# Fused chunked cross-attention: two 128-token steps of scores, softmax and attention worked on as one, with a new order on every engine

## The diff under test

A "frame" of 256 tokens takes the place of two steps. One frame's scores fill both banks whole, and the two mask matmuls of a quarter become one of 512 columns. Row maximum, subtraction, exponential, row sum and reciprocal are one instruction per frame on 1024 columns in place of two on 512; GpSimd's multiplication, the transposes and the two copies that follow them stay at 512. The attention's 96 matmuls of a frame follow each other; within them the loop over the two crossings of quarter and row half (`turn`) is now inside the loop over the three products, so that eight tile places are taken in turn where four were. TensorE's order in a frame is: scores, attention of two frames before, first transposes, two Q or K projections, a V projection, second transposes, an output projection. The orders of ScalarE, VectorE and GpSimd are new as well; `probs` has two buffers of 1024 columns where it had four of 512. The ring of three banks stays, taken four times in a frame.

```diff
--- before.py
+++ after.py
...
+HALF = UNIT // 2
...
+FRAMES = UNITS * 2
...
+CTX_LOAD, CTX_SPLIT, QK, V_PROJ, MASK_LOAD, MASKED = -7, -4, -3, -2, -4, -1
+TURN, ATTEND, X_LOAD, Y_PROJ = 1, 2, 2, 4
...
+def projections(f):
+    return [j for j in (2 * (f - QK), 2 * (f - QK) + 1) if 0 <= j < UNITS * 4]
...
-        probs = [sb(f"probs{i}", [P, 4 * P], F32) for i in range(4)]
-        pt_hi = [sb(f"pt_hi{i}", [P, 4 * P], F16) for i in range(2)]
-        pt_lo = [sb(f"pt_lo{i}", [P, 4 * P], F16) for i in range(2)]
...
+        probs = [sb(f"probs{i}", [P, 2 * UNIT], F32) for i in range(2)]
+        pt_hi = [sb(f"pt_hi{i}", [P, 2, UNIT], F16) for i in range(2)]
+        pt_lo = [sb(f"pt_lo{i}", [P, 2, UNIT], F16) for i in range(2)]
...
+        def ring_bank(f, slot):
+            return ring[(4 * f + slot) % 3][:, :]
+        def qk_bank(j):
+            return ring_bank(j // 2 + QK, j % 2)
+        def v_bank(w):
+            return ring_bank(w + V_PROJ, 2)
+        def y_bank(y):
+            return ring_bank(y + Y_PROJ, 3)
+        def emptied(f, slot):
+            turn = 4 * f + slot - 3
+            while turn >= 4 * QK:
+                f, slot = turn // 4, turn % 4
+                j = 2 * (f - QK) + slot
+                if slot < 2 and j < UNITS * 4:
+                    v, j = j // 4, j % 4
+                    return (qk_hi_done, 4 * v + j + 1) if j < G else (q_lo_done, v * G + j - 1)
+                w = per_frame(f, V_PROJ, FRAMES)
+                if slot == 2 and w is not None:
+                    return v_lo_done, w + 1
+                y = per_frame(f, Y_PROJ, FRAMES)
+                if slot == 3 and y is not None:
+                    return y_masked, y + 1
                 turn -= 3
             return None
...
+            def normalise(f):
+                w = per_frame(f, 0, FRAMES)
+                if w is not None:
+                    wait(pool, inv_done, w + 1)
+                    for s in range(2):
+                        p4 = step_of(probs[w % 2][:, :], s).rearrange("p b (a k) -> p b a k", k=CHUNK)
+                        inv = row_inv[w % 2][:, :].rearrange("p (b s a) -> p b s a", b=2, s=2)[:, :, s, :]
+                        pool.tensor_tensor(p4, p4, inv.unsqueeze(3).to_broadcast([P, 2, 4, CHUNK]), ALU.mult) \
+                            .then_inc(normed, 1)
...
+            for f in range(FIRST, LAST):
+                find_rstd(f)
+                add_x(f)
+                split_context(f)
+                split_o(f)
+                split_k(f)
+                normalise(f)
...
+            def copy_pt(r):
+                wait(act, turned, r + 1)
+                wait(act, attended, r // 2 - 1)
+                nc.scalar.activation(pt_hi[r // 2 % 2][:, r % 2, :], t_bank[:, :], ACT.Copy).then_inc(pt_hi_done, 1)
...
+            def exponentials(f):
+                w = per_frame(f, 0, FRAMES)
+                if w is not None:
+                    wait(act, shifted, w + 1)
+                    nc.scalar.activation(probs[w % 2][:, :], probs[w % 2][:, :], ACT.Exp).then_inc(exp_done, 1)
...
+            for f in range(FIRST, LAST):
+                copy_v(f)
+                if f != CTX_SPLIT:
+                    copy_context(f)
+                copy_o(f)
+                for r in turns(f, TURN)[:1]:
+                    copy_pt(r)
+                early, late = projections(f)[:1], projections(f)[1:]
...
+                for j in early:
+                    copy_qk(j)
...
+                exponentials(f)
...
+                for j in late:
+                    copy_qk(j)
+                for r in turns(f, TURN)[1:]:
+                    copy_pt(r)
+                write_out(f)
...
+            def maxima(f):
+                w = per_frame(f, 0, FRAMES)
+                if w is not None:
+                    wait(dve, scored, w + 1)
+                    dve.tensor_reduce(row_max[w % 2][:, :], in_heads(s_bank[:, :]), AX.X, ALU.max).then_inc(max_done, 1)
+            def shift_scores(f):
+                w = per_frame(f, 0, FRAMES)
+                if w is not None:
+                    wait(dve, max_done, w + 1)
+                    wait(dve, turned, 2 * (w - 1))
+                    dve.tensor_tensor(in_heads(probs[w % 2][:, :]), in_heads(s_bank[:, :]),
+                                      row_max[w % 2][:, :].unsqueeze(2).to_broadcast([P, 16, CHUNK]),
+                                      ALU.subtract).then_inc(shifted, 1)
+            def split_pt(r):
+                wait(dve, pt_hi_done, r + 1)
+                dve.tensor_tensor(pt_lo[r // 2 % 2][:, r % 2, :], t_bank[:, :], pt_hi[r // 2 % 2][:, r % 2, :],
+                                  ALU.subtract).then_inc(pt_lo_done, 1)
...
+            def sums(f):
+                w = per_frame(f, 0, FRAMES)
+                if w is not None:
+                    wait(dve, exp_done, w + 1)
+                    dve.tensor_reduce(row_sum[w % 2][:, :], in_heads(probs[w % 2][:, :]), AX.X, ALU.add) \
+                       .then_inc(sum_done, 1)
+            def inverses(f):
+                w = per_frame(f, 0, FRAMES)
+                if w is not None:
+                    wait(dve, sum_done, w + 1)
+                    wait(dve, normed, 2 * (w - 1))
+                    dve.reciprocal(row_inv[w % 2][:, :], row_sum[w % 2][:, :]).then_inc(inv_done, 1)
...
+            for f in range(FIRST, LAST):
+                mask_y(f)
+                split_v(f)
+                maxima(f)
+                shift_scores(f)
+                for r in turns(f, TURN)[:1]:
+                    split_pt(r)
+                of_q = [j for j in projections(f) if j % 4 >= G]
...
+                for j in of_q[:1]:
+                    split_q(j)
+                statistics(f)
+                find_masked(f)
+                sums(f)
+                inverses(f)
...
+                for j in of_q[1:]:
+                    split_q(j)
+                for r in turns(f, TURN)[1:]:
+                    split_pt(r)
...
+            def scores(f):
+                w = per_frame(f, 0, FRAMES)
+                if w is None:
+                    return
+                v = w // 2
+                if w % 2 == 0:
...
+                wait(pe, shifted, w)
+                def place(quarter):
+                    up, side = CHUNK * (quarter % 2), quarter // 2
+                    rows = slice(QUARTER * quarter, QUARTER * (quarter + 1))
+                    dst = half_of(s_bank, side)[up:up + CHUNK, :].rearrange("p (s g c k) -> p s g c k", s=2, g=G, c=2)
+                    return rows, dst, (QUARTER * quarter, up)
+                for quarter in range(4):
+                    rows, dst, where = place(quarter)
+                    cols = masked[v % 2][rows, HALF * (w % 2):HALF * (w % 2) + HALF].rearrange("p (s x) -> p s x", s=2)
+                    nc.tensor.matmul(dst.rearrange("p s g c k -> p s g (c k)"), neg_w[rows, :],
+                                     cols.unsqueeze(2).to_broadcast([QUARTER, 2, G, STEP]),
+                                     start=True, stop=False, skip_group_check=True, tile_position=where)
+                for s in range(2):
                     for g in range(G):
                         for c in range(2):
-                            chunk = slice((2 * q + c) * CHUNK, (2 * q + c + 1) * CHUNK)
+                            t0 = HALF * (w % 2) + STEP * s + CHUNK * c
+                            chunk = slice(t0, t0 + CHUNK)
                             for k, (a, b) in enumerate(((HI, HI), (HI, LO), (LO, HI))):
                                 for quarter in range(4):
-                                    rows, dst, place = scores(quarter)
+                                    rows, dst, where = place(quarter)
                                     ins = nc.tensor.matmul(
-                                        dst[:, g, c, :], q_sb[v % 2][rows, g, a, chunk], k_sb[v % 2][rows, g, b, chunk],
-                                        start=False, stop=k == 2, skip_group_check=True, tile_position=place)
-                    ins.then_inc(scored, 1)
...
+            def attend(f):
+                w = per_frame(f, ATTEND, FRAMES)
+                if w is None:
+                    return
+                wait(pe, pt_lo_done, 2 * w + 2)
+                wait(pe, v_lo_done, w + 1)
+                wait(pe, o_hi_done, w)
...
+                for s in range(2):
                     for g in range(G):
-                        for turn in range(2):
-                            for k, (part, pt) in enumerate(((HI, pt_hi), (LO, pt_hi), (HI, pt_lo))):
+                        for k, (part, pt) in enumerate(((HI, pt_hi), (LO, pt_hi), (HI, pt_lo))):
+                            for turn in range(2):
                                 for quarter in range(4):
                                     c, side, up = (quarter + turn) % 2, quarter // 2, quarter % 2
-                                    rows = slice(64 * c, 64 * c + 64)
```

(241 more changed lines are left out.)

414 lines of the change are left out of this document (118 added, 296 removed).

## The computation

```python
def proj(t, W, b):                                   # N, C, T = 16, 256, 2048
    t = t.transpose(0, 2, 1) @ W.T + b
    return t.reshape(N, T // 64, 64, 8, 32)
qh, kh, vh = proj(ctx, Wq, bq), proj(ctx, Wk, bk), proj(ctx, Wv, bv)
scores = einsum('bnqhd,bnkhd->bnhqk', qh, kh) / sqrt(32)
scores = scores + where(km[:, :, None, None, :] > 0, 0.0, -1e9)
attn = softmax(scores, axis=-1)
out = einsum('bnhqk,bnkhd->bnqhd', attn, vh).reshape(N, T, C)
out = (out @ W_out.T + b_out).transpose(0, 2, 1) * masks + x
mu, var = mean(out, axis=2), mean(square(out - mu), axis=2)
return (out - mu) * rsqrt(var + 1e-5)                # over the tokens of a channel
```

## Baseline

| what | before |
|---|---|
| median of 3 runs | 1225.18 us (1221.77 to 1228.47) |
| the profiled execution: its own time, its span | 1216.5 us, 1214.6 us |
| granted TensorE clock, mean | 0.995 |
| busy: TensorE matmuls, its weight loads | 1164.6 us (96%), 978.3 us (81%) |
| busy: VectorE, ScalarE, GpSimd | 1025.8 us (84%), 865.9 us (71%), 908.6 us (75%) |
| the chain that ended last: TensorE, issue, VectorE | 94%, 2%, 1% of the span |
| exponential, 128x512, ScalarE | 641 ns |
| copy of the context on ScalarE, 128x1024 (600 to 613 us) | 1060 ns |
| row sum, 128x512, VectorE | 675 ns |
| copy of one transposed step on ScalarE, then its low half on VectorE | 598 ns, 645 ns |
| first, second and third pass of a Q or K projection, one matmul | 441, 397, 395 ns |

### One profiled run, no edit

How to read it: one execution, slowest core, us unless ns; L and a number is a source line. 1 busy time by engine, 2 the same in 40 slices (tenths; PEclk the granted TensorE clock), 3 DMA queues, 4 the chain that set the end, 5 groups by cost and what they waited for, 6 DMA issues and landing times.

```text
span 1214.6 us, 68069 instructions
## 1 busy us (share of the span) xinstructions
PE 1164.6 (96%) x30488; PEld 978.3 (81%) x30488; DVE 1025.8 (84%) x1906; ACT 865.9 (71%) x1482; POOL 908.6 (75%) x840
## 2 busy tenths in 40 slices
PE   7999999999999999999999999999999999999983
PEld 5888888888888888888888888887888888888872
DVE  3888898889888898888888888888988888888994
ACT  5766776866867777776777767768677776767764
POOL 3777877877877777877778778777777777787764
PEclk9999999999999999999999999999999999999998
DMA  4222142233323233142232422332232332413213
GB/s 122 73 90 81 55 159 90 82 124 102 105 90 115 91 112 120 63 142 88 100 125 67 139 89 92 115 103 103 90 112 94 110 104 82 141 66 123 91 54 142
DMA packets 63875, 122.87 MB, mean 101 GB/s; under 512 B 5216, under 2 KB 6240, under 8 KB 63584
## 3 DMA queue, kind: packets, MB, share of 16 engines
q1 hardware_dynamic: 63584, 118.51, 29.7%
HBM read 84.94 MB, written 33.55 MB: 98 GB/s over the span
## 4 chain that ended last, share of the span: by engine, by line
PE 94%; issue 2%; DVE 1%; ACT 1%; DMA 1%; POOL 0%; SPq 0%; ACTq 0%; DVEq 0%; POOLq 0%
PE ring_bank L676 44%; PE ring_bank L794 15%; PE t_bank L749 12%; PE o_bank L735 10%; PE s_bank L712 8%; PE s_bank L703 5%; DMA w_rows<-in_L_xattn_W_in_dram 0%; DMA x_sb<-in_x_dram 0%; ACT w_t L532 0%; POOL z_sb L401 0%; DVE probs L587 0%; DVE row_max L574 0%; ACT w_rows L532 0%; DVE stats L625 0%; DVE pt_lo L599 0%
## 5 line engine op out<-in xcount | busy, mean ns | idle before, releaser
L444 POOL TENSOR_TENSOR probs<-probs,row_inv 128x512 f32<-128x512 f32 x256 | 267.4, 1045 | 206.0 <-DVE row_inv L594 205.9
L487 ACT ACTIVATE pt_hi<-t_bank 128x512 f16<-128x512 f32 x256 | 153.2, 598 | 217.6 <-PE t_bank L749 217.3
L574 DVE TENSOR_REDUCE row_max<-s_bank 128x8 f32<-128x512 f32 x256 | 176.6, 690 | 141.5 <-PE s_bank L712 138.3
L676 PE MATMUL ring_bank<-ctx_hi,w_hi 128*128 128x512 f32 x512 | 184.5, 441 | 0.1
L409 POOL TENSOR_TENSOR k_sb<-k_whole,k_sb 128x512 f16<-128x512 f32 x128 | 148.5, 1160 | 44.9 <-ACT k_sb L512 44.8
L436 POOL TENSOR_TENSOR ctx_lo<-ctx_raw,ctx_hi 128x512 fp32r<-128x512 f32 x127 | 162.3, 1298 | 24.2 <-ACT ctx_hi L457 24.1
L599 DVE TENSOR_TENSOR pt_lo<-t_bank,pt_hi 128x512 f16<-128x512 f32 x256 | 165.2, 645 | 13.6 <-ACT pt_hi L487 13.4
L401 POOL TENSOR_TENSOR z_sb<-y_sb,x_sb 128x512 f32<-128x512 f32 x128 | 163.5, 1278 | 16.0 <-DVE y_sb L611 16.0
L587 DVE TENSOR_TENSOR probs<-s_bank,row_max 128x512 f32<-128x512 f32 x256 | 174.1, 680 | 0.0
L580 DVE TENSOR_REDUCE row_sum<-probs 128x8 f32<-128x512 f32 x256 | 172.7, 675 | 1.3 <-ACT probs L521 1.3
L749 PE MATMUL t_bank<-ident,probs 128*128 128x128 f32 x1024 | 167.7, 286 | 1.7 <-issue 1.6
(11 more groups left out here) (62 smaller groups left out, 2495.5 us busy)
## 6 DMA issues: line engine op xcount, KB each, us to landing
ctx_raw<-in_ctx_dram SPq DMA_DIRECT2D x64, 512.0 KB, 4.8
x_sb<-in_x_dram SPq DMA_DIRECT2D x64, 512.0 KB, 5.7
mask<-in_mask_Bx1x_ff_dram SPq DMA_DIRECT2D x64, 256.0 KB, 5.7
out_dram<-w_rows SPq DMA_DIRECT2D x32, 512.0 KB, 3.7
out_dram<-w_t SPq DMA_DIRECT2D x32, 512.0 KB, 3.7
w_rows<-in_L_xattn_W_in_dram SPq DMA_DIRECT2D x3, 256.0 KB, 5.1
w_rows<-in_L_xattn_W_out_dram SPq DMA_DIRECT2D x1, 256.0 KB, 5.9
b_in_col<-in_L_xattn_b_in_dram SPq DMA_DIRECT2D x1, 3.0 KB, 5.0
```

The costliest lines, as they stand in the source:

```text
L444: pool.tensor_tensor(p3, p3, inv, ALU.mult).then_inc(normed, 1)
L574: dve.tensor_reduce(by_row(row_max[r % 2]), s_rows(), AX.X, ALU.max).then_inc(max_done, 1)
L676: ins = nc.tensor.matmul(dst, w[:, w_block(matrix, co, ci), :], a[:, ci, :], start=k == 0 and ci == 0, stop=k == 2 and ci == G - 1)
```

## Expected

The prediction took TensorE to bound the kernel, at about 9.0 us a frame, 128 times. Savings of 0.12 us (mask matmuls) and half of 0.18 us (attention) made 0.21 us a frame, 27 us in all: 1198 us, between 1162 and 1230.

## Timing with the edit

New time over old: 1.1338, so slower.

The changed kernel took 1387.03 us (median of 4 runs, 1382.05 to 1392.1), the kernel before 1223.5 us beside it; the ratio is 1.1338 with a 95% interval of 1.1309 to 1.1367. It is 13% slower, where 1198 us was forecast. The profiled execution has a span of 1389.8 us at a mean granted clock of 0.941.

A forecast was written before the change was run, and what follows sets the result against it.

The forecast's parts named there:

- Only what leaves TensorE's own stream counts: TensorE's chain, gapless over 94% of the span: a frame costs about 9.0 us, 128 times, so only work removed there saves.
- The sum of 0.21 us saved in a frame: On TensorE's chain: fewer mask matmuls plus half the possible attention gain save 0.21 us a frame, 27 us in all.
- the mask matmuls 0.12 us: TensorE's mask matmuls: one set of twice the columns takes between 0.23 and 0.46 us; midpoint saving 0.12 us a frame.
- the attention 0.09 us: TensorE's attention: eight places in turn could close its gap to the scores, 0.18 us a frame; half was counted.
- The longer softmax passes lie beside this chain: Softmax on the other engines: passes make some 6.5 us, while first transposes come a frame and 1 us after scores' end.
- The strongest way to slower is VectorE's fixed order: VectorE: late last low half makes each attention wait 0.5 us, losing 64 us, about 1262 us; chance of slower overall 0.13.

## Afterwards

### Why the prediction was wrong

The prediction said 1198 us, faster, with a range of 1162 to 1230 us; the kernel took 1387.03 us, slower by 13%. The main cause is the supply of TensorE's instructions. The change puts the scores and the attention of 256 tokens next to each other, 196 matmuls on small tiles with as many weight loads, which take 2.0 us where nothing stops them. Instructions come in blocks of 16 KB, 256 instructions or about 127 matmuls, and in this kernel a block was there about 3.4 us after the end of the block before the last. In the dense stretch a block is used up in 1.32 us, so TensorE stood still in the middle of the attention with nothing to wait for. Such time, which the profile calls "issue", made 174 us of the chain's 1389.8 us, against 28 us of 1214.6 us before. Two runs show the cause. The same instructions with two projections and four transposes between scores and attention took 1190.62 us, with 15 us of issue. And with the third product of scores and attention left out, which makes the dense stretch 132 matmuls and leaves the order of every engine alone, the kernel took 1102.79 us, with 22 us of issue.

Point by point:

- "Only what leaves TensorE's own stream counts." This is the step that failed. It took the chain before, which ran almost without a gap, for a property of the matmuls, and left out that their instructions have to be fetched. Before, scores and attention of one step were 100 matmuls, fewer than a block, and the projections that followed gave the next block its time: 127 matmuls lasted 4.7 us. Two steps in one made them 196. The Trainium skill names such blocks in "Advanced Engine Details and Errata", section "ISA Cache": cache lines of 16 KB or 256 instructions, two of them. The trace agrees with the size, 236 packets of 16 KB for 3.87 MB, and with stops at whole numbers of blocks. It also agrees with two lines: the packet that a stop waited for began a median 0.99 us after the block before the last was used up, as if its place had to come free first, and of all packets between the first and the last stop none began more than 1.8 us ahead of that point. The section's other figure, 128 KB on TensorE, shows in nothing here.
- The sum of 0.21 us saved in a frame, 27 us in all: the mask matmuls 0.12 us, the attention 0.09 us. In frames without a stop more was saved: they took 8.62 us where two steps took 9.00 us. The mask matmuls gave 0.12 us as said, 0.34 us for one set of 512 columns against two of 0.23 us. The attention gave 0.08 us, 0.88 us against two of 0.48 us, so that this term had the right size by luck: it was put down to the eight tile places taken in turn, and with four places put back the attention took the same 0.88 us and the kernel 1386.75 us. The sum left out the second transposes, which now follow a V projection and not small tiles and took 0.44 us where 0.59 us was usual. With scores and attention apart the kernel came 2.7% below the one before, 32 us: its frames of 8.88 us account for 15 us, and issue, down from 28 us to 15 us, for 13 us.
- "The longer softmax passes lie beside this chain." This held. The maximum took 1216 ns for 1024 columns, TensorE waited 5.5 us in all for the transposes' low halves, and with two products in place of three, VectorE did the same work in a span of 1100.9 us.
- "The strongest way to slower is VectorE's fixed order": each attention would wait 0.5 us for the last low half of the probabilities, and the time would be about 1262 us. Slower came, but not in this way: the attention waited for the low half three times, 0.9 us in all. The stops were not among the ways considered.
- A part that the prediction had no term for is the clock. After 3.68 us of standstill the granted clock went from 2.4 to 1.2 GHz, and twelve matmuls took 4.34 us and not 2.80. The chain spent 133 us on matmuls at the lower level. A pair of projection matmuls started every 0.86 us there and every 0.47 us at the upper level, so at the upper level these 133 us would have been some 73: the low clock cost about 60 us, an estimate. The kernel with scores and attention apart points the same way: TensorE's part of its chain is 1130 us and not 1166 us, though its frames without a stop are 0.26 us longer, 33 us in 128, which makes 69 us by this count. The Trainium skill says in "TensorE: Matmul & The Clock Gate", part 1, that the array's clock is let through at half rate after idle time; the trace agrees, with 0.51 granted over 2.6 us behind the standstill.

What stays open is how much of the stops comes from packets that other transfers held back. They do not need such transfers: 35 of the 88 stops, with next to no data moving in the 1.5 us ahead of their packet, make 59 us of the 157 us. But in a quarter of the stops the packet began more than 2.2 us after the end of the block before the last, against a median of 0.99 us, and the longest one shown had a store and a mask load on the queues; no run took these transfers away.

### What to carry to other kernels

A chain without a gap says that TensorE's instructions arrived in time in the order in which they stand, not that they will in another one. Count the instructions of every dense stretch of small matmuls: 196 in a row ran dry here, 100 hardly did (28 us of issue in all), and twelve projection matmuls and four transposes, which had to be done anyway, were worth 196 us of 1387 when they stood in between. The stops cost more than their own length, since the clock fell after some of them. Idle time of TensorE in the middle of a group of matmuls that waits for no semaphore, put down to "issue", is the sign to look for, with the instruction queue's packets beside it.

### What was not expected of the hardware

An instruction block of 16 KB took 0.98 us to move, but TensorE resumed only 1.22 to 1.57 us after the packet had ended (5th to 95th percentile of 88 stops of the changed kernel). Transposes of four 128x128 tiles took 0.59 us after small tiles and 0.44 us after matmuls on whole 128x128 tiles; with scores and attention apart, six projection matmuls took 1.60 us after the scores and 1.40 us after transposes. So a change from small tiles to whole ones cost 0.15 to 0.2 us each time.
